# Bias table's column transfers on ScalarE's queue, x loaded first, weights scaled behind the statistics

## The chip, the cores and the metric

One Trainium2 chip, all eight cores, one program on each. The metric is the device time of the slowest core in microseconds. Cores 0 to 3 work on image 0 and cores 4 to 7 on image 1; each core repeats layer 0 for its whole image and writes a quarter of the output.

## What is computed

```python
def na2d(x, qkv_w, qkv_b, rpb, proj_w, proj_b):       # 64x64 positions, 4 heads of 32, window 7x7
    qkv = x @ qkv_w.T + qkv_b
    q, k, v = ...                                      # q scaled by 32 ** -0.5
    attn = einsum("bnhwd,bnhwijd->bnhwij", q, k[window])
    attn = softmax(attn + rpb[:, bih, biw])            # the bias depends on the place in the window
    return einsum("bnhwij,bnhwijd->bnhwd", attn, v[window]) @ proj_w.T + proj_b

# layer 0
v = _gn(x)                                             # 32 groups of 4 channels, over the image
y = _ln(na2d(_ln(v, g1, be1), ...), g2, be2) @ w1.T + bl1;  r = y + v
y = _ln(relu(_ln(r, g3, be3) @ w2.T), g4, be4) @ w3.T + bl3;  x = x + y + r
# layer 1: causal linear attention over the tokens, then a mixture of 8 experts, top 2
```

The weights are scaled by the norms' gains (g1 to g4) on the chip, the constants for the norms' shifts (be1 to be4) come from small products with the unscaled weights.

## The kernel before

The program has four stages, each a block with its own instruction list per engine; all five engines meet at a barrier at the end of each. The change is in the first. No scheduler is at work: the order on each engine is the order of the code, and engines wait for each other by named semaphores (a DMA adds 16, an instruction 1).

Stage 1, on one image of 128 channels by 4096 positions:

- **Loads.** SyncE's queue: keep (per-channel vectors, the identity, the group average and others, 329 KB), x in four parts of 512 KB (channels in partitions), then the token-major copy xT in four parts. ScalarE's queue: prep (seven 128x128 weights, 448 KB), rpb, rows and own_band.
- **Statistics.** VectorE takes `bn_stats` of x as it arrives, the mean and the square go through `groupavg` on TensorE, POOL takes the root. The scale and the shift are broadcast to 128 columns (`wide_in`, function `widen`), transposed by TensorE and copied by ScalarE into `wide_rows`.
- **Weights.** VectorE's `gain` scales w1, w3, WQ, WK, WV, and ScalarE makes W2; TensorE makes six products of one column (`wq_be` and its neighbours), centres w1 and w3, and so on. Two more columns, b1 and b3, are widened as the statistics are. VectorE's last step ahead of the loop is the column bpc.
- **The loop.** For eight blocks of 512 tokens: POOL multiplies by the wide scale (`scaled`, rT out of xT), VectorE adds the wide shift (`normalised`) and takes statistics, VectorE and ScalarE apply them, TensorE transposes into Y and makes the keys and, in groups of four slices, the values, which ScalarE copies into `vtok` (`store_v`).
- **The bias table.** SyncE stores it in memory in three steps, each waiting for the one before: a fill of `column_bias` (from `far`, a constant that POOL sets); 24 small transfers of columns of the negated rpb into it, and three large fills of `bias_table`; twelve row transfers from `column_bias` into `bias_table`. Eight loads then bring it to the tile `tab`, which VectorE waits for as its last act of the stage.
- **Values.** Nine groups of values go from `vtok` to memory by SyncE (`values_out`); one of them ahead of the tab loads and eight behind them. The second stage loads them in another layout.

Stage 2 is the neighbourhood attention; its first instruction on TensorE is a matmul of scores (L1032). In the rows, L361 are the products of values, L366 their stores, L1044 the transposes of probabilities, L190 fillers without use that keep TensorE busy.

## Time and profile before

| | us |
|---|---|
| median of three runs | 282.46 |
| the three runs | 280.89, 282.46, 282.54 |
| the profiled execution | 281.96 |
| its span, core 3, the slowest | 280.2 |
| spans of cores 0 to 7 | 276.7, 278.3, 279.6, 280.2, 279.8, 277.4, 278.6, 279.1 |
| mean granted TensorE clock | 0.951 to 0.957 |
| busy on core 3: TensorE, VectorE, ScalarE, POOL | 230.5, 202.5, 166.2, 149.7 |

The span is from the first to the last instruction of a core. Times in the rows below count from its start. A queue of an engine is written with a q: SPq are SyncE's DMA issues and ACTq those of ScalarE; the duration of such a row is the time of issuing, not of the transfer.

### The profile page before, as it was taken

How to read it: one execution, taken by the hardware profiler on the slowest of the kernel's cores; microseconds unless marked ns; L12 is line 12 of the kernel's file. 1: busy time of each engine (PE TensorE's matmuls, PEld its weight loads, DVE VectorE, ACT ScalarE, POOL GpSimd, SP SyncE). 2: the span in 40 equal slices, each digit the busy share in tenths (PEclk: the TensorE clock that was granted, in tenths of full speed). 3: DMA queues.
4: the chain of work that ended last, by engine and by line, in shares of the span. 5: the costliest groups of instructions: out<-in, count | busy, mean ns of one | idle time of the engine just before them, and what ended most of it. 6: DMA issues, size and time to landing. Idle time of an engine off the chain costs nothing. (4 is left out here: it accounts for less than half of the span.)

```text
span 280.2 us, 9098 instructions; the slowest of 8 cores (276.7 to 280.2 us)
## 1 busy us (share of the span) xinstructions
PE 230.5 (82%) x3177; PEld 171.6 (61%) x3177; DVE 202.5 (72%) x1027; ACT 166.2 (59%) x503; POOL 149.7 (53%) x195
## 2 busy tenths in 40 slices
PE   1266698639999999979999987886999976988984
PEld 1242476425878787767777775675888774855431
DVE  1669989204676898878889976786677874584995
ACT  1001598606877768675768882845788654625453
POOL 5036966607765857766685973555354460011363
PEclk9999599965899999999999999996899999999999
DMA  7958325992342323330000000000000000000002
GB/s 166 325 147 123 60 45 116 193 261 82 93 110 76 89 82 86 87 102 6 2 5 5 5 2 2 2 1 0 0 2 2 2 0 0 2 1 0 0 0 77
DMA packets 23113, 16.54 MB, mean 59 GB/s; under 512 B 4199, under 2 KB 21660, under 8 KB 23068
## 3 DMA queue, kind: packets, MB, share of 16 engines
q1 hardware_dynamic: 22912, 15.50, 23.1%
q8 instruction: 25, 0.41, 0.6%
q10 hardware_dynamic: 156, 0.46, 0.5%
q14 instruction: 20, 0.16, 0.2%
HBM read 12.11 MB, written 4.31 MB: 59 GB/s over the span
## 5 line engine op out<-in xcount | busy, mean ns | idle before, releaser
L169 POOL TENSOR_TENSOR rs<-ve,halfneg 128x4 f32<-128x4 f32 x32 | 33.0, 1030 | 51.3 <-DVE ve L161 51.0
L979 ACT ACTIVATE E<-S,smin 128x140 f32<-128x140 f32 x128 | 51.0, 401 | 13.0 <-DVE smin L917 12.2
L875 POOL TENSOR_TENSOR FR<-E,erec 128x280 f32<-128x280 f32 x64 | 41.0, 653 | 9.6 <-DVE erec L926 8.3
L917 DVE CUSTOM_DVE_ANT_0 S<-SP,tab 128x140 f32<-128x140 f32 x128 | 32.8, 294 | 11.2 <-PE SP L1032 11.2
L1044 PE MATMUL PP<-keep,FR 128*112 128x128 f32 x256 | 38.0, 284 | 3.6 <-DVE PT L906 2.2
L1044 PEld LDWEIGHTS PP<-keep,FR 128*112 128x112 f32 x256 | 27.5, 135 | 13.6 <-issue 7.2
L1032 PE MATMUL SP<-KEY,Q 32*32 32x140 f32 x1024 | 24.5, 306 | 7.3 <-PEq L380 7.3
L906 ACT ACTIVATE PT<-PP 112x512 f32<-112x512 f32 x32 | 18.9, 591 | 18.7 <-PE PP L1044 18.7
L979 ACT ACTIVATION_READ_ACCUMULATOR E<-S,smin 128x1 f32 x128 | 24.2, 189 | 0.0
L1032 PEld LDWEIGHTS SP<-KEY,Q 32*32 32x32 f32 x1024 | 14.6, 109 | 15.3 <-issue 12.8
L906 DVE COPY PT<-PP 112x512 f32<-112x512 f32 x32 | 21.9, 685 | 0.1
L1060 PE MATMUL OP<-PT,V 112*32 112x64 f32 x1024 | 17.6, 220 | 1.3 <-issue 1.3
L926 DVE RECIPROCAL erec<-esum 128x2 f32<-128x2 f32 x64 | 10.1, 158 | 10.7 <-ACT E L979 10.6
L1060 PEld LDWEIGHTS OP<-PT,V 112*32 112x32 f32 x1024 | 15.1, 110 | 4.1 <-issue 3.9
L237 ACT ACTIVATE att<-rT,nb,rs 128x128 f32<-128x128 f32 x32 | 13.6, 485 | 0.0
L1429 POOL TENSOR_TENSOR half<-prod 128x256 f32<-128x256 f32 x8 | 5.8, 726 | 13.8 <-ACT prod L1467 13.8
L538 POOL TENSOR_TENSOR trs<-tve,halfneg 128x4 f32<-128x4 f32 x8 | 8.6, 1079 | 7.4 <-DVE tve L704 7.3
L1423 POOL TENSOR_TENSOR rs<-ve,halfneg 128x4 f32<-128x4 f32 x2 | 2.0, 1008 | 19.8 <-DVE ve L1543 19.8
L573 ACT ACTIVATE yn<-rT,tnb,trs 128x128 f32<-128x128 f32 x16 | 7.0, 484 | 8.8 <-DVE tnb L711 8.8
L279 DVE SCALAR_TENSOR_TENSOR xT<-Z,rs,xT 128x128 f32<-128x128 f32 x28 | 7.9, 344 | 5.9 <-PE Z L184 4.1
L528 POOL TENSOR_TENSOR rT<-xT,wide_rows 128x512 f32<-128x512 f32 x8 | 11.4, 1426 | 1.3 <-ACT wide_rows L589 1.3
L361 PEld LDWEIGHTS VP<-WV,Y 128*112 128x112 f32 x72 | 9.4, 186 | 4.1 <-issue 3.3
(304 smaller groups left out, 598.8 us busy)
## 6 DMA issues: line engine op xcount, KB each, us to landing
V<-values SPq DMA_DIRECT2D x72, 56.0 KB
att<-in_x SPq DMA_DIRECT2D x4, 512.0 KB, 9.6
xT<-in_xt SPq DMA_DIRECT2D x4, 512.0 KB, 10.4
values<-vtok SPq DMA_DIRECT2D x9, 224.0 KB, 3.4
tab<-bias_table SPq DMA_DIRECT2D x8, 210.0 KB
bias_table<-far SPq DMA_DIRECT2D x3, 210.0 KB
EW<-in_expw SPq DMA_DIRECT2D x1, 512.0 KB
out<-oT SPq DMA_DIRECT2D x4, 128.0 KB, 1.7
```

The source lines that it names most:

```text
L169: inc(nc.gpsimd.tensor_tensor(rs[k][:, m, :], ve[k][:, m % 2, :], halfneg[:], ALU.pow), f"rs{k}")
L237: inc(nc.scalar.activation(xn[:, m % 2, tile(t)], rT[:, m, tile(t)], ACT.Identity, bias=nb[3][:, m, t:t + 1], scale=rs[3][:, m, t:t + 1]), ...
L361: ins = nc.tensor.matmul(bank[0:CHK, tile(n)], Yflat[:, j * CHK:(j + 1) * CHK], WV[:], start=True, stop=True)
L528: nc.gpsimd.tensor_tensor(tiled(rT[:, m, :]), tiled(xT[:, m, :]), wide_row("scale"), ALU.mult).then_inc(xs_ready, 1)
L875: nc.gpsimd.tensor_tensor(frames[:, g % DEEP], E[:, g % DEEP], erec[:, g % DEEP, :].unsqueeze(2).broadcast_to([P, 2, NK]), ALU.mult).then_ ...
L906: ins = nc.scalar.activation(dst, src, ACT.Copy) if on_act(g) else nc.vector.tensor_copy(dst, src)
L917: nc.vector.tensor_tensor_reduce(S[:, g % DEEP, t, :], SP[h][:, t * NK:(t + 1) * NK], tab[:, g // HEADS % 2, h, row_class(m, t), :], 1.0, ...
L926: nc.vector.reciprocal(erec[:, g % DEEP, :], esum[:, g % DEEP, :]).then_inc(rec_done, 1)
L979: nc.scalar.activation(E[:, g % DEEP, t, :], S[:, g % DEEP, t, :], ACT.Exp, bias=smin[:, g % DEEP, t:t + 1], scale=-1.0, accum_out=esum[:, ...
L1032: ins = mm(SP[h][j * NQ:(j + 1) * NQ, t * NK:(t + 1) * NK], Q[hs, m % 2, t * STRIPS + s, :], KEY[hs, r0:r0 + KR, s * QC:s * QC + KC], star ...
L1044: ins = nc.tensor.transpose(PP[g % 2][0:CHK, at:at + P], FR[:, g % DEEP, (2 * t + c) * CHK:(2 * t + c + 1) * CHK], ident)
L1060: ins = mm(OP[hs, 2 * NQ * s:2 * NQ * (s + 1)], V[:, m + c, s, hs], PT[:, (HEADS * n + h) % PTS, c, :, j * NQ:(j + 1) * NQ], start=c == 0, ...
```

## The change

Five things are moved; no computation is added or taken away.

- SyncE loads x first, then keep and prep, then half of xT, the three fills of `bias_table` together, and the other half of xT.
- The fill of `column_bias` and the 24 column transfers are issued by ScalarE. It waits for the fill and for the negated rpb (now VectorE's first instruction).
- The nine value stores all stand behind the tab loads, each waiting for its group.
- The statistics go ahead of everything else on TensorE and VectorE: scaling the weights, the six products, b1 and b3 and their widening come behind the widening of scale and shift. ScalarE's W2 comes behind its first two copies, the copy of b1 and b3 is a third one, in a bank that values use too, for which TensorE (before each group of values) and POOL (before the shifts) wait.
- TensorE has one filler instead of three ahead of its loop.

```diff
             @block.sync
             def _(sp):
-                sp.dma_start(keep[:], kept).then_inc(kept_in, 16)
                 for c in range(XPARTS):
                     ...
                     sp.dma_start(X[:, part], x[:, part]).then_inc(x_in[c], 16)
+                sp.dma_start(keep[:], kept).then_inc(kept_in, 16)
+                sp.dma_start(prep_in[:], prep).then_inc(prep_ready, 16)
...
-                values_out(sp, 0, vtok[:, 0])
                 sp.wait_ge(table_steps, TABLE_OUT)
                 ...
-                for i in range(1, groups_of(NBLK - 1)[0]):
+                for i in range(groups_of(NBLK - 1)[0]):
                     values_out(sp, i, vtok[:, i])
...
             @block.scalar
             def _(act):
-                act.dma_start(prep_in[:], prep).then_inc(prep_ready, 16)
-                act.dma_start(rpb_in[:], rpb).then_inc(prep_ready, 16)
+                act.dma_start(rpb_in[:], rpb).then_inc(small_in, 16)
                 act.dma_start(row[:], rows).then_inc(small_in, 16)
                 act.dma_start(own_band[:], own).then_inc(small_in, 16)
+                act.wait_ge(pool_set, 1)
+                act.dma_start(cdram.rearrange("c h q a k -> (c h q) (a k)"), far[0:96, 0:13 * KC]).then_inc(columns_set, 16)
+                act.wait_ge(columns_set, 16)
+                act.wait_ge(w_scaled, 1)
+                for cc, c0 in enumerate((0, QC, W - QC)):
+                    for qc in range(QC):
+                        ...
+                        act.dma_start(cdram[cc, :, qc, :, at:at + K],
+                                      rpb_neg[:, :, idx:idx + K]).then_inc(table_steps, 16)
...
+                    if n == 1:
+                        act.wait_ge(kept_in, 16)
+                        act.wait_ge(prep_ready, 16)
+                        nc.scalar.activation(W2[:], w123_in[:, 1, :], ACT.Copy, scale=vec[:, VI["g3"]:VI["g3"] + 1]).then_inc(w_scaled, 1)
...
-                warm(VP[0], 3)
+                warm(VP[0], 1)
...
                         for i in groups_of(k - 1):
+                            pe.wait_ge(wide_ready, 3)
                             wait(pe, v_stored, i - 1)
```

SyncE, from the loads to the last value store; before (`att` is where x lands):

```order
L449 DMA keep<-in_kept 128x657
L452 DMA att<-in_x 128x1024 x4
L456 DMA column_bias<-far 96x182 [waits pool_set]
L460 DMA xT<-in_xt 128x1024 x2
L470 DMA column_bias<-rpb_neg 4x13x7 [waits rpb_negated,table_steps]
L470 DMA column_bias<-rpb_neg 4x13x7 x7
L473 DMA bias_table<-far 128x420
...
L483 DMA bias_table<-column_bias 12x8x98 [waits table_steps]
L483 DMA bias_table<-column_bias 12x8x98 x11
L372 DMA values<-vtok 112x4x128 [waits v_stored]
L490 DMA tab<-bias_table 32x12x140 [waits table_steps]
```

and now:

```order
L452 DMA att<-in_x 128x1024 x4
L453 DMA keep<-in_kept 128x657
L454 DMA prep_in<-in_prep 128x896
L463 DMA xT<-in_xt 128x1024 [waits pool_set]
L463 DMA xT<-in_xt 128x1024
L460 DMA bias_table<-far 128x420 x3
L463 DMA xT<-in_xt 128x1024 x2
L470 DMA bias_table<-column_bias 12x8x98 [waits table_steps]
L470 DMA bias_table<-column_bias 12x8x98 x11
L476 DMA tab<-bias_table 32x12x140 [waits table_steps]
L476 DMA tab<-bias_table 32x12x140 x7
L373 DMA values<-vtok 112x4x128 [waits v_stored] x4
```

The small fill and the columns are gone from SyncE, and no value store stands ahead of the tab loads.

ScalarE, from its first issue to the first activation of the loop; before:

```order
L546 DMA prep_in<-in_prep 128x896
L547 DMA rpb_in<-in_rpb 4x169
L548 DMA row<-in_rows 1x384
L549 DMA own_band<-in_own 1x2
L584 ACT_TABLE_LOAD [waits prep_ready]
L584 ACTIVATE W<-prep_in,keep 128x128 [waits kept_in]
L589 ACTIVATE wide_rows<-KP 128x128 [waits wide_turned,pool_set]
L589 ACTIVATE wide_rows<-TB 128x384 [waits wide_turned]
L573 ACTIVATE yn<-rT,tnb,trs 128x128 [waits y_nb,cols_done]
```

and now:

```order
L533 DMA rpb_in<-in_rpb 4x169
L534 DMA row<-in_rows 1x384
L535 DMA own_band<-in_own 1x2
L537 DMA column_bias<-far 96x182 [waits pool_set]
L544 DMA column_bias<-rpb_neg 4x13x7 [waits w_scaled,columns_set]
L544 DMA column_bias<-rpb_neg 4x13x7 x23
L580 ACT_TABLE_LOAD
L580 ACTIVATE wide_rows<-KP1 128x128 [waits wide_turned]
L580 ACTIVATE wide_rows<-TB1 128x128 [waits wide_turned]
L586 ACTIVATE W2<-prep_in,keep 128x128 [waits prep_ready,kept_in]
L580 ACTIVATE wide_rows<-VP1 128x256 [waits wide_turned,pool_set]
```

The load of the activation table, and every activation, now stand behind 25 more issues.

TensorE, from its first product to the second centred weight; before:

```order
L747 MATMUL PREP<-keep,prep_in 128x1 [waits prep_ready,kept_in]
L748 MATMUL PREP<-keep,prep_in 128x1
L749 MATMUL PREP<-keep,prep_in 128x1
L750 MATMUL PREP<-keep,prep_in 128x1
L751 MATMUL PREP<-keep,prep_in 128x1
L752 MATMUL PREP<-keep,prep_in 128x1
L754 MATMUL KP<-mom,keep 128x2 [waits gn_mom]
L756 MATMUL PREP<-w1g,keep 128x128 [waits w_scaled]
L757 MATMUL PREP<-w3g,keep 128x128
```

and now:

```order
L747 MATMUL KP<-mom,keep 128x2 [waits gn_mom,kept_in]
L743 MATMUL KP<-keep,wide_in 128x128 [waits wide_set]
L743 MATMUL TB<-keep,wide_in 128x128 [waits wide_set]
L752 MATMUL PREP<-keep,prep_in 128x1 [waits prep_ready]
L753 MATMUL PREP<-keep,prep_in 128x1
L754 MATMUL PREP<-keep,prep_in 128x1
L755 MATMUL PREP<-keep,prep_in 128x1
L756 MATMUL PREP<-keep,prep_in 128x1
L757 MATMUL PREP<-keep,prep_in 128x1
L759 MATMUL PREP<-w1g,keep 128x128 [waits w_scaled]
L760 MATMUL PREP<-w3g,keep 128x128
```

The six products and the centred weights have moved behind the group average and the two transposes.

## Rows read from the trace of the kernel before

**Rows 1.** Page, core 3, 40 slices of 7.0 us: clock, and what the DMAs moved.

```profile
PEclk9999599965899999999999999996899999999999
...
GB/s 166 325 147 123 60 45 116 193 261 82 93 110 76 89 82 86 87 102 6 2 5 5 5 2 2 2 1 0 0 2 2 2 0 0 2 1 0 0 0 77
```

**Rows 2.** Timeline, SyncE's issues: start, duration (us), queue, line, operation, count.

```profile
3.33 0.86 SPq L456 DMA_DIRECT2D column_bias<-far  x1
...
14.27 3.01 SPq L470 DMA_DIRECT2D column_bias<-rpb_neg  x8
...
28.02 0.34 SPq L473 DMA_DIRECT2D bias_table<-far  x1
34.25 9.23 SPq L483 DMA_DIRECT2D bias_table<-column_bias  x12
...
46.04 4.13 SPq L490 DMA_DIRECT2D tab<-bias_table  x8
50.21 9.93 SPq L372 DMA_DIRECT2D values<-vtok  x8
```

**Rows 3.** SyncE's own waits: us in total, times, longest.

```profile
SPq L470 <- DMA column_bias<-far: 6.9, 1, 6.9
SPq L483 <- DMA bias_table<-far: 5.9, 1, 5.9
```

**Rows 4.** Line 380, the stage's end, on VectorE: ns, start.

```profile
L380 DVEq COMPARE_BRANCH  x1: 53/53/53, 57.1 to 57.1; - x1
```

**Rows 5.** Timeline, core 3: ScalarE's last store of values, the next stage's first matmul.

```profile
53.41 0.58 ACT L366 ACTIVATE vtok<-VP 112x512 f32<-112x512 f32 x1
...
60.90 1.96 PE L1032 MATMUL SP<-KEY,Q 32*32 32x140 f32 x64 [7.30 <-PEq L380]
```

**Rows 6.** The same two of core 2.

```profile
55.15 0.58 ACT L366 ACTIVATE vtok<-VP 112x512 f32<-112x512 f32 x1
...
61.18 1.95 PE L1032 MATMUL SP<-KEY,Q 32*32 32x140 f32 x64 [5.79 <-PEq L380]
```

**Rows 7.** Tile values, issues of stores: ns (least, middle, most), starts.

```profile
L372 SPq DMA_DIRECT2D values<-vtok x9: 304/639/1262, 43.5 to 59.5; - x9
```

**Rows 8.** Timeline of the start of the stage, core 3.

```profile
2.05 0.54 ACTq L549 DMA_DIRECT2D own_band<-in_own  x1
...
6.02 1.28 ACT L584 ACT_TABLE_LOAD   x1 [6.02 <-DMA rpb_in<-in_rpb]
...
6.08 0.56 PE L747 MATMUL PREP<-keep,prep_in 128*128 128x1 f32 x2 [6.08 <-DMA rpb_in<-in_rpb]
...
8.21 0.56 PE L752 MATMUL PREP<-keep,prep_in 128*128 128x1 f32 x2
...
12.42 2.70 DVE L621 BATCH_NORM_STATS2 stat<-att 128x6 f32<-128x512 f32 x4 [0.49 <-DMA att<-in_x]
...
16.48 0.78 PE L756 MATMUL PREP<-w1g,keep 128*128 128x128 f32 x2
...
18.16 0.22 DVE L638 COPY wide_in<-gn_bias 128x128 f32<-128x128 f32 x1
...
18.87 0.28 ACT L589 ACTIVATE wide_rows<-KP 128x128 f32<-128x128 f32 x1 [11.16 <-PE KP L760]
...
20.59 1.67 DVE L687 TENSOR_TENSOR rT<-rT,wide_rows 128x512 f32<-128x512 f32 x1 [1.06 <-POOL rT L528]
...
23.56 0.68 DVE L687 TENSOR_TENSOR rT<-rT,wide_rows 128x512 f32<-128x512 f32 x1
```

**Rows 9.** Timeline of TensorE in the second stage, core 3.

```profile
69.02 1.95 PE L1044 MATMUL PP<-keep,FR 128*112 128x128 f32 x8
...
72.94 1.09 PE L1044 MATMUL PP<-keep,FR 128*112 128x128 f32 x8
```

**Rows 10.** Windows of core 4: busy us by engine, granted clock, DMA share, GB/s.

```profile
236.00:238.00 2.00, 2.00 (x7) 1.20 (x6) 0.14 (x1) 1.44 (x3) 0.00 (x0) 0.56 0.00 0
```

More of the change, by code:

```diff
@@ L539, in _ @@
                     scaled(m + 2)
+                pool.wait_ge(wide_ready, 3)
                 for m in range(SHIFTED):
@@ L580, in store_y @@
                                              TB[m % 2][:].rearrange("p (r c) -> p r c", c=W), ACT.Copy).then_inc(y_stored, 1)
-                act.wait_ge(kept_in, 16)
-                act.wait_ge(prep_ready, PREP_IN)
-                nc.scalar.activation(W2[:], w123_in[:, 1, :], ACT.Copy, scale=vec[:, VI["g3"]:VI["g3"] + 1]).then_inc(w_scaled, 1)
-                act.wait_ge(pool_set, SET_ALL)
-                for part in (slice(0, 1), slice(1, len(WIDE))):
-                    act.wait_ge(wide_turned, part.start + 1)
+                for n, part in enumerate((slice(0, 1), slice(1, 2), slice(2, len(WIDE)))):
+                    act.wait_ge(wide_turned, n + 1)
                     nc.scalar.activation(wide_rows[:, part, :].rearrange("p k n -> p (k n)"),
-                                         (TB if part.start else KP)[1][:, part.start * P:part.stop * P],
+                                         (KP, TB, VP)[n][1][:, part.start * P:part.stop * P],
                                          ACT.Copy).then_inc(wide_ready, 1)
+                    if n == 1:
+                        act.wait_ge(kept_in, 16)
+                        act.wait_ge(prep_ready, 16)
+                        nc.scalar.activation(W2[:], w123_in[:, 1, :], ACT.Copy, scale=vec[:, VI["g3"]:VI["g3"] + 1]).then_inc(w_scaled, 1)
+                        act.wait_ge(pool_set, SET_ALL)
                 act.wait_ge(cols_done, 6)
@@ L638, in widen @@
                     nc.vector.tensor_copy(wide_in[:, n, :], column[:].broadcast_to([P, P])).then_inc(wide_set, 1)
-                dve.wait_ge(prep_made, 1)
-                plus(b3[:], w3_be, "bl3")
-                plus(b1[:], w1_be, "bl1")
                 dve.wait_ge(gn_avg, 1)
@@ L657, in _ @@
                 widen(1, gn_bias)
+                dve.wait_ge(prep_ready, 16)
+                gain(w1g[:], w123_in[:, 0, :], "g2")
+                gain(w3g[:], w123_in[:, 2, :], "g4")
+                gain(WQ[:], wqkv_in[:, 0, :], "g1", -DH ** -0.5)
+                gain(WK[:], wqkv_in[:, 1, :], "g1")
+                gain(WV[:], wqkv_in[:, 2, :], "g1")
+                dve.wait_ge(prep_made, 1)
+                plus(b3[:], w3_be, "bl3")
+                plus(b1[:], w1_be, "bl1")
+                dve.wait_ge(cols_done, 2)
+                widen(2, b1)
+                widen(3, b3)
                 nc.vector.tensor_scalar(bq[:], wq_be, vec[:, VI["bq"]:VI["bq"] + 1], -DH ** -0.5, ALU.add,
@@ L743, in _, with widened @@
                 mm = nc.tensor.matmul
+                v = lambda n: vec[:, VI[n]:VI[n] + 1]
+                def widened(n):
+                    return nc.tensor.transpose((KP, TB, VP, VP)[n][1][:, tile(n)], wide_in[:, n, :], ident)
                 pe.wait_ge(kept_in, 16)
-                pe.wait_ge(prep_ready, PREP_IN)
-                v = lambda n: vec[:, VI[n]:VI[n] + 1]
+                pe.wait_ge(gn_mom, 2)
+                mm(gsum, groupavg, mom[:], start=True, stop=True).then_inc(gn_avg, 1)
+                for n in range(2):
+                    pe.wait_ge(wide_set, n + 1)
+                    widened(n).then_inc(wide_turned, 1)
+                pe.wait_ge(prep_ready, 16)
                 mm(wq_be, wqkv_in[:, 0, :], v("be1"), start=True, stop=True)
```

64 lines of the change are left out of this document (22 added, 42 removed).

## The prediction

> **What bounds the kernel now.** I read the page first, then the order of SyncE's DMA issues, then what closes the first stage, then the start of that stage. The profiled execution took 281.96 us, of which the slowest core, core 3, spans 280.2; 1.8 us lie around the span, and the median of the three times, 282.46, is 0.5 above the profiled one.
>
> The first stage (statistics, normalisation, keys, values, bias table) ends at a barrier of all engines. The page shows two things near it: TensorE's granted clock is at half (1.2 of 2.4 GHz) about slices 8 to 10, and the DMA engines carry most where nothing computes [rows 1]. On core 3 ScalarE's last store of values ends at 53.99, and the next stage's first matmul starts at 60.90 [rows 5]: 6.9 us in which only transfers run. Two chains end there. SyncE issues the tab loads from 46.04, then the remaining eight value stores up to 60.14 [rows 2]. VectorE waits for the tab loads until 57.1 [rows 4]. So both hang on how late SyncE gets to the table. Going back: the row transfers start at 34.25, after 5.9 us of waiting for the last fill of the bias table, issued at 28.02; the column transfers start only at 14.27, after 6.9 us for the small fill issued at 3.33, which sits behind x in the same queue [rows 2, 3]. No engine before 54 waits for the table: its lateness costs only the gap.
>
> **The table's new path.** The 24 column transfers leave SyncE for ScalarE, and the fill ahead of them too. ScalarE issued four loads by 2.59, the last in 0.54 [rows 8]; the three small ones without prep's end near 2.2, then comes the fill. A store to memory landed 2.5 us after its issue (the last row transfer, 43.48, to the first tab load, 46.04) to 5.9 (the last table fill) [rows 2, 3]; as x is loading beside it I take 4: the fill is in at 6.2. Eight columns took 3.01 [rows 2]; the second and third eight were somewhat slower, so I take 9.6 for 24, and 13 as the upper end (24 at 0.54). The columns are issued by 15.8 and landed by about 18. SyncE meanwhile queues x, keep, prep, half of xT, the three table fills, the rest of xT. The fills have 2.8 + 1.0 MB ahead of them; at the 246 GB/s that slices 0 and 1 average [rows 1] that is 15.6 us, from 2 on; the fills' 0.63 MB are slow, 123 and 60 GB/s in slices 3 and 4, where most of them went; at 100 that is 6.3 more. They land at 24. Rows from 24 instead of 34.25; then 9.2 of issue, 2.5 to landing and 4.1 for the tab issues, the spacing of before [rows 2]: SyncE is free at 40, and the table is in at about 47 (57.1 less 10). By 54 that leaves 7 us of slack, so the table's own uncertainty costs nothing. The value stores then follow ScalarE one by one, and the last needs its ordinary issue only.
>
> **The end of the stage.** Last store of values, 0.64 for the issue (the middle of the nine [rows 7]), 0.76 from SyncE's last issue to the first matmul (60.14 to 60.90): 1.4 instead of 6.9 on core 3, a gain of 5.5. The rest of the cores have less gap to lose, since those whose x arrives late compute later: on core 2 the store ends at 55.73 and the next stage starts at 61.18 [rows 6], a gain of 4.05. By the same reading of all eight cores (last store plus 1.4) the longest span left is core 2's: 279.6 less 4.05. The slowest core goes from 280.2 to 275.6, so this term is **-4.6**, not -5.5.
>
> **The start of the stage: x first, scaling later.** keep and prep (0.33 + 0.45 MB) no longer go ahead of or beside x. At 246 GB/s that is 3.1 us; the bounds are 0.4 (one issue less ahead of x) and 3.5. The statistics of the last parts start at 12.42 after a short wait [rows 8], so they follow x. keep, behind x, costs 1.3 and arrives before the statistics need it. The broadcast of gn_bias then ends at 15.3 instead of 18.38.
>
> What used to lie ahead of the statistics now lies behind that: on VectorE five scalings (about 1.0), two adds and two broadcasts; on TensorE six products, 6.08 to 8.77, 2.7 us [rows 8]. They are in series: two transposes (0.7), six products (2.7), adds and broadcasts (0.6), then what was there before, the two centred products (1.2 [rows 8]), copies and the last column, in part overlapped, 1.9 together. 5.9 us after 15.3 is 21.2 for VectorE's first normalised block, against 20.59 before. The scalings are hidden under the six products; without that cover they would add 1.0.
>
> ScalarE has its own way to that point. Its columns end at 15.8, and the activation table load, 1.28 at 6.02 before, in idle time [rows 8], now follows them, with no wait of its own: free at 17.1. The copies of the wide rows start there instead of at 18.87; queued behind them is W2, on which the centred products now hang too: in all 3.4 us from ScalarE's being free to the first block, 20.5. This is below 21.2 by 0.7; every us of ScalarE beyond 17.8 costs one. The Trainium skill, in ScalarE: Activation LUTs, section What ACT_TABLE_LOAD costs, adds a drain of 1.38 us to a load of 1.28 us. The trace shows the next activation 1.30 after the load's start and no drain; by the page the sum would be 0.7 worse.
>
> VectorE's first block took 1.67, while POOL scaled its second block beside it, and 0.68 where POOL stood still [rows 8]. POOL starts its two blocks at about 17.4 and is done before 21.2, so 1.0 comes back. Start term: 0.6 - 1.0 = **-0.4**, with the bounds -1.5 and, if x gains only 0.4, +2.3. The loop behind it keeps its order and its time: from the first block on it goes on VectorE. TensorE has one filler instead of three after its preparation; the clock may fall earlier than the half clock of slice 4 [rows 1], under a VectorE that is busy anyway. I take nothing for it; some transposes doubled would cost under 1. The new waits on wide_ready (TensorE before values, POOL before the shifts) are met 10 us ahead.
>
> **The clock after the gap.** In the gap before the second stage the clock fell to half and stayed there until about 72 (slices 8 to 10 [rows 1]). In that time TensorE ran without pause: eight transposes 1.95 against 1.09 later, for instance [rows 9]. The groups from 60.90 to 72.29 sum to some 12 us, and to some 7.2 at the durations at full clock: 4.8 is the most to be had, zero the least. With a gap of 1.8 us the nearest row is the 1.9 us gap at 235: on core 3 the clock stays up through it (slice 33) [rows 1], on cores 1, 4, 6 and 7 it falls, about 3 us long (0.56 in core 4's row) [rows 10]. Half of 4.8, **-2.4**, since half the cores should keep the clock and the others lose a shorter piece.
>
> **Sum.** -4.6 - 0.4 - 2.4 = -7.4 on the slowest core. Against the profiled execution 274.6, against the median **275.1**.
>
> **Rivals.**
> First, ScalarE's issues are slower than SyncE's, or the fill arrives late behind x all the same. For it: x fills all 16 engines until 14 or so [rows 1], and the last parts of x, issued by 3.3, were there only after 12. Against it: prep's 0.45 MB, in ScalarE's queue, were there by 6.0 under the same load [rows 8]. With the fill at 9 and 24 issues at 0.45 ScalarE is free at 21; 3.2 are lost of 7.4: 278.3. The Trainium skill, in DMA: Bandwidth & Descriptors, section Issuing engines are not separate DMA queues, says that DMAs of different issuers run on the same 16 engines and interleave, and that several issuers save only the time of issuing. By that rule the fill takes its turn between x's packets, and prep's arrival agrees with it.
>
> Second, the clock is no better than before, in the short gap or by thin work behind it: 277.5. For it, four cores of eight at 235.
>
> Third, the clock stays up everywhere and x comes 3.5 earlier: 4.6 + 0.8 + 4.2 gives 272.9.
>
> Fourth, **slower**: ScalarE is the bound of the whole stage. One mechanism: the fill lands as late as it did, at 14.2 or later, and 24 issues and the table load stand between it and the wide rows, so nobody normalises. Price: 14.2 + 9.6 + 1.3 + 3.4 = 28.5 for the first block instead of 21.2; 7.3 lost, and each us later one more. It decides from a fill at about 14: from there all of the 7.4 is eaten; at 17 it is 285.2. Only x ahead of it could do that, and x itself comes earlier.
>
> Fifth, the change doesn't do what it says: the fills of the bias table, behind 3.8 MB, land no earlier than before (34), so rows and tab stay where they are, 282. It would need fill transfers at a third of the rate I took.
>
> **Chances.** The forecast, 273.5 to 277, 0.50; the first 0.17; the second 0.14; the third 0.09; the fourth 0.04; the fifth, with small losses that eat most of the gain, 0.06. The range takes the forecast and the first three: 272 to 280. A measurement of this kernel tells about 1% from no change, 279.6 to 285.3 here. Faster by over 1%: the forecast, second, third and most of the first, 0.86. Within: 0.11. Slower: 0.03, the far part of the fourth.
>
> **What would show it.** In the changed kernel: the fill's wait on ScalarE ends at 6 to 7, its last column is issued by 16; the first row transfer on SyncE at 20 to 26; the last value store is SyncE's last issue, right behind ScalarE's last store; the gap before the next stage is 1.5 to 2 us on every core; VectorE's first block starts at 20.5 to 22 and takes 0.7. TensorE's clock at 56 to 70 tells whether the third term came. I am wrong if ScalarE's wide rows come after 19, or if the table is still what the barrier waits for.

## The result

| | us |
|---|---|
| before, median of 14 runs | 282.12 (280.43 to 293.56) |
| after, median of 14 runs | 283.91 (282.32 to 301.41) |
| ratio after to before, 95% interval | 1.0069 (1.0036 to 1.0101) |
| profiled execution of after, its span (core 1) | 284.68, 282.9 |
| spans of cores 0 to 7 | 282.2, 282.9, 275.5, 280.5, 279.6, 280.4, 281.4, 280.0 |
| mean granted TensorE clock | 0.974 to 0.993 |

The forecast was 275.1 us, 272 to 280: 7.4 us faster. The kernel became 1.9 us slower, so the forecast missed by 9 us and its range does not hold the result. Within 1% of before had the chance 0.11.

In some executions the cores of a die run at a lower clock throughout; all ratios here leave those executions out, times of single executions are of the others, and where a kernel had few others I give instead the median span of the cores whose mean clock stayed above 0.94 (the cores' median).

### The profile page after: what moved, and what is told of

Read it like the earlier page. It is cut to its first block and busy times, and to the rows that moved or that the text cites. A ratio compares the mean times of both kernels' runs of the same rounds, so it can differ in the third digit from the quotient of the medians.

```text
span 282.9 us, 9099 instructions; the slowest of 8 cores (275.5 to 282.9 us)
## 1 busy us (share of the span) xinstructions
PE 225.5 (80%) x3173; PEld 168.4 (60%) x3173; DVE 201.8 (71%) x1027; ACT 166.4 (59%) x504; POOL 150.2 (53%) x195
## 5 line engine op out<-in xcount | busy, mean ns | idle before, releaser
L1046 PEld LDWEIGHTS PP<-keep,FR 128*112 128x112 f32 x256 | 26.7, 133 | 13.9 <-issue 7.3
L908 ACT ACTIVATE PT<-PP 112x512 f32<-112x512 f32 x32 | 18.9, 592 | 16.9 <-PE PP L1046 16.7
L1034 PE MATMUL SP<-KEY,Q 32*32 32x140 f32 x1024 | 23.0, 287 | 1.9 <-PEq L381 1.1
L514 POOL TENSOR_TENSOR rT<-xT,wide_rows 128x512 f32<-128x512 f32 x8 | 11.2, 1411 | 15.1 <-ACT wide_rows L580 15.1
L1034 PEld LDWEIGHTS SP<-KEY,Q 32*32 32x32 f32 x1024 | 13.8, 103 | 8.9 <-issue 6.5
L580 ACT ACT_TABLE_LOAD x1 | 1.3, 1283 | 28.9 <-issue 28.9
L928 DVE RECIPROCAL erec<-esum 128x2 f32<-128x2 f32 x64 | 10.2, 160 | 9.1 <-ACT E L981 8.9
L524 POOL TENSOR_TENSOR trs<-tve,halfneg 128x4 f32<-128x4 f32 x8 | 9.2, 1146 | 7.3 <-DVE tve L700 7.1
L159 DVE BATCH_NORM_AGGREGATE mvs<-bn 128x2 f32<-128x6 f32 x128 | 11.8, 156 | 0.0
## 6 DMA issues: line engine op xcount, KB each, us to landing
xT<-in_xt SPq DMA_DIRECT2D x4, 512.0 KB, 14.8
```

The source lines that it names most:

```text
L159: inc(nc.vector.bn_aggr(mvs[k][:, d, t, :], bn[k][:, d, t, :]), f"mv{k}")
L514: nc.gpsimd.tensor_tensor(tiled(rT[:, m, :]), tiled(xT[:, m, :]), wide_row("scale"), ALU.mult).then_inc(xs_ready, 1)
L908: ins = nc.scalar.activation(dst, src, ACT.Copy) if on_act(g) else nc.vector.tensor_copy(dst, src)
L928: nc.vector.reciprocal(erec[:, g % DEEP, :], esum[:, g % DEEP, :]).then_inc(rec_done, 1)
L1034: ins = mm(SP[h][j * NQ:(j + 1) * NQ, t * NK:(t + 1) * NK], Q[hs, m % 2, t * STRIPS + s, :], KEY[hs, r0:r0 + KR, s * QC:s * QC + KC], star ...
L1046: ins = nc.tensor.transpose(PP[g % 2][0:CHK, at:at + P], FR[:, g % DEEP, (2 * t + c) * CHK:(2 * t + c + 1) * CHK], ident)
```

## The profile after

First the page of core 1, whose lines answer to [rows 1] (slices of 7.07 us, TensorE's busy tenths added).

```profile
PE   0040639797999999999999997977999967898994
...
PEclk9999999999999999999999999995999999999987
...
GB/s 194 281 286 50 13 47 129 242 77 134 84 122 83 83 86 83 83 138 11 2 5 6 3 2 2 2 1 0 1 3 0 0 2 0 3 0 0 1 0 75
```

The half clock of slices 8 to 10 is gone. But in slice 3 (21 to 28 us) TensorE does nothing, and the DMA engines move only 50 GB/s, falling to 13 in the next. Where little computes and little is loaded, look for an engine that issues. The timeline of the start of the stage says who, in the places of [rows 2] and [rows 8]:

```profile
1.99 0.33 ACTq L537 DMA_DIRECT2D column_bias<-far  x1
...
10.17 2.47 DVE L610 BATCH_NORM_STATS2 stat<-att 128x6 f32<-128x512 f32 x4 [0.70 <-DMA att<-in_x]
10.37 18.50 ACTq L544 DMA_DIRECT2D column_bias<-rpb_neg  x24
...
15.82 0.22 DVE L627 COPY wide_in<-gn_bias 128x128 f32<-128x128 f32 x1
...
18.43 0.57 PE L757 MATMUL PREP<-keep,prep_in 128*128 128x1 f32 x2
...
28.91 1.28 ACT L580 ACT_TABLE_LOAD   x1 [28.91 <-issue]
30.20 0.28 ACT L580 ACTIVATE wide_rows<-KP 128x128 f32<-128x128 f32 x1
...
30.98 0.80 PE L759 MATMUL PREP<-w1g,keep 128*128 128x128 f32 x2 [11.99 <-ACT W L586]
...
32.25 0.29 DVE L661 COPY w1c<-PREP 128x128 f32<-128x128 f32 x1 [12.27 <-PE PREP L760]
```

The scale and shift are ready at 16.0 and the six products at 19.0, both about as forecast. ScalarE, which must copy them, issues column transfers until 28.9. The table load and the copies follow; TensorE has waited 12.0 us for W2 by then, VectorE 12.3 for TensorE. On core 2 the 24 issues took 13.82 us in place of 18.50, and its second stage starts at 61.8, 4.4 us ahead of core 1's; its span is 275.5 us instead of 280 to 283, with 3 us of the difference to core 1 behind that start.

The end of the stage on core 1, against [rows 2, 5]:

```profile
44.05 4.01 SPq L476 DMA_DIRECT2D tab<-bias_table  x8
48.10 17.73 SPq L373 DMA_DIRECT2D values<-vtok  x9
...
64.92 0.58 ACT L367 ACTIVATE vtok<-VP 112x512 f32<-112x512 f32 x1
...
66.25 1.25 PE L1034 MATMUL SP<-KEY,Q 32*32 32x140 f32 x64 [1.08 <-PEq L381]
...
69.30 0.73 PE L1034 MATMUL SP<-KEY,Q 32*32 32x140 f32 x32 [0.61 <-DVE smin L919]
```

ScalarE's last store of values ends at 65.50 and the next stage starts 0.75 us later, where before it took 4.9 on this core and 6.9 on core 3. It opens with 64 score matmuls in 1.25 us, where [rows 5] has 1.96.

Put side by side, medians over the eight cores of one profiled execution each (us; the last three columns are experiments, below):

| | before | after | columns on SyncE | fillers only | values ahead |
|---|---|---|---|---|---|
| first block's shift added | 23.2 | 33.4 | 22.1 | 23.6 | 23.1 |
| last store of values ends | 55.0 | 65.3 | 53.9 | 55.2 | 55.1 |
| from there to the next stage | 5.5 | 0.8 | 4.4 | 4.7 | 2.6 |
| next stage starts | 60.3 | 66.1 | 58.3 | 60.3 | 57.6 |
| from there to the core's end | 218.4 | 215.1 | 217.4 | 214.9 | 214.6 |

After against before: 10.2 lost at the start, 4.7 gained in the gap, 3.3 gained behind it. That leaves 2.2, and the ratio says 1.9. The loop between the first two rows takes 31.8 us in either kernel.

## The experiments

The theory after reading the traces: ScalarE's issues of tiny transfers cost more while another queue has the DMA engines full, and ScalarE is needed at 16 us. Rivals: the late fill is the cost; the late table load is; the weights behind the statistics are.

**Everything but the move to ScalarE.** Fill and columns go back to SyncE, the fill behind prep_in, the columns behind the last part of xT.

```diff
+                sp.dma_start(cdram.rearrange("c h q a k -> (c h q) (a k)"), far[0:96, 0:13 * KC]).then_inc(columns_set, 16)
                 for c in range(XTPARTS):
                     ...
+                sp.wait_ge(columns_set, 16)
+                sp.wait_ge(w_scaled, 1)
+                for cc, c0 in enumerate((0, QC, W - QC)):
+                    for qc in range(QC):
+                        ...
+                        sp.dma_start(cdram[cc, :, qc, :, at:at + K],
+                                      rpb_neg[:, :, idx:idx + K]).then_inc(table_steps, 16)
...
             def _(act):
                 ...
-                act.dma_start(cdram.rearrange("c h q a k -> (c h q) (a k)"), far[0:96, 0:13 * KC]).then_inc(columns_set, 16)
-                act.wait_ge(columns_set, 16)
-                act.wait_ge(w_scaled, 1)
-                for cc, c0 in enumerate((0, QC, W - QC)):
-                    ...
```

> The changed kernel, with the fill of column_bias and its 24 column transfers issued by SyncE again (the fill behind prep, the columns behind the last part of xT); everything else stays as changed. Theory A, ScalarE's queue is what the stage waits for: ScalarE is free from the start, VectorE's first normalised block starts at about 21.5 instead of 32 to 33.5, the next stage at 55 to 57 instead of 61.8 to 66.9, and the time falls to 273 to 277, a ratio to before of 0.97 to 0.98. Theory B, the moved scalings and products delay the loop: first block at 28 or later, time at 281 to 284. Theory C, the 24 issues are slow wherever they are and the table becomes late: the first block at 21.5, but the next stage starts only after 60, time 280 or more.

Two executions took 278.54 and 280.34 us (before on that chip 279.62 and 280.25), too few for a ratio and not the 273 to 277 expected; the cores' median is 275.0 against 276.8. The same kernel again:

> The same kernel as the one with fill and columns issued by SyncE, for a ratio: everything of after but the move to ScalarE. Its cores' spans were 274.8 us in the middle against 276.8 of before: with the start at 21.5 us and the gap still 2 to 5 us on most cores, a ratio of 0.990 to 0.995. If the move to ScalarE is not what costs, it is 1.005, as after.

Ratio 0.9917 (0.9867 to 0.9967), cores' median 276.1 against 278.7. The first block's shift is added at 22.1, 1.1 us earlier than before and 11.3 earlier than in after. So the move to ScalarE is the loss, and x first with the weights behind it is a small gain. But the gap has come back to 4.4 us. Core 1 of the second run; the last two lines are SyncE's waits for stores of values (us in total, times, longest) and the nine issues (ns: least, middle, most):

```profile
15.52 14.23 SPq L472 DMA_DIRECT2D column_bias<-rpb_neg  x24
32.29 9.23 SPq L479 DMA_DIRECT2D bias_table<-column_bias  x12
43.36 5.20 SPq L485 DMA_DIRECT2D tab<-bias_table  x8
48.60 10.07 SPq L373 DMA_DIRECT2D values<-vtok  x9
...
53.68 0.59 ACT L367 ACTIVATE vtok<-VP 112x512 f32<-112x512 f32 x1
...
59.09 1.95 PE L1033 MATMUL SP<-KEY,Q 32*32 32x140 f32 x64 [5.16 <-PEq L381]
...
SPq L67 <- DMA values<-vtok: 3.0, 5, 2.0
...
L373 SPq DMA_DIRECT2D values<-vtok x9: 305/550/1386, 48.6 to 58.3; - x9
```

SyncE too needs 0.59 us for a column behind its own xT and table fills, and then 10.07 us for nine value stores. Not all of that is issuing: `values_out` lets a store wait until the one four places ahead of it has landed, and 3.0 of the 10.07 us are this wait. It ends 4.4 us behind ScalarE's last store.

**What the issue price hangs on.** SyncE holds the table fills and half of xT (1.6 MB) until the columns have landed:

```diff
                     if c == 2:
+                        sp.wait_ge(table_steps, 16 * 3 * QC)
                         for n in range(3):
```

> The changed kernel, but SyncE holds back the three fills of bias_table and the second half of xT until the 24 columns have landed. It asks why 24 issues on ScalarE took 13.8 to 18.6 us. Theory A1, they are slowed by the transfers of the other queue that fill the DMA engines: with nothing of SyncE's left after about 17, the issues behind that cost 0.4 each, the 24 take 10 to 13, and ScalarE is free at 22 to 24, 4 to 6 us earlier; the time falls by 2 to 5 below the changed kernel, unless the fills then land late. Theory A2, an issue on ScalarE costs what it costs (0.77 on average): the 24 still take 17 to 18.6 and the time is that of the changed kernel.

The first block's shift is added at 26.9, so 6.5 us of the 10.2 come back; the 24 issues took 9.8 to 14.0 us on the eight cores. One execution took 277.18 us, the cores' median is 274.2 against 276.8.

> The same kernel as the one in which SyncE holds the table fills and half of xT until the 24 columns have landed, for a ratio: everything of after, ScalarE's issues included, with 1.6 MB fewer queued while they run. Its first block started at 25 to 27 us, 5 to 8 us ahead of after's, its second stage opened 1.1 us behind the stores and at the full clock: cores at 274.2 us against 276.8, a ratio of 0.988 to 0.993. If what else is queued has no part in the price of ScalarE's issues, it is that of after, 1.005, or worse.

Its ratio of 1.013 says nothing of the change, since four cores stood at a clock near 0.92 in both executions behind it; the cores' median is 274.6 against 278.7 of before. The ratio expected of the whole kernel isn't shown; that the cores are 4 us shorter is.

**The fill alone.** SyncE waits for the fill before it loads anything:

```diff
             def _(sp):
+                sp.wait_ge(columns_set, 16)
                 for c in range(XPARTS):
```

> After, with SyncE waiting for the fill of the column table (ScalarE's, 68 KB) ahead of the loads of x, so that nothing else is in flight. It says what the landing of the fill is made of: it took 8.4 us in after, issued at 2.0 us in the midst of x's 2 MB. If it waits for x's bytes, it lands here in 2 to 3 us, at about 4.5; if the time is its own, at 9 to 10. The columns still wait for rpb_neg and are then issued while x fills the DMA engines: if the issue price follows what the engines have queued, they take 0.6 to 0.8 us each again. x comes 3 us later, and with it all behind it, so the kernel is not faster than after.

After first, then this kernel, both core 1, the tile `column_bias`: issues in ns (least, middle, most), first and last start; the last line is that of the fill, the only one whose landing is recorded.

```profile
L544 ACTq DMA_DIRECT2D column_bias<-rpb_neg x24: 269/422/2957, 10.4 to 28.5; - x24
...
L537 ACTq DMA_DIRECT2D column_bias<-far x1: 333/333/333, 2.0 to 2.0; - x1
...
DMA to landing us min/median/max: 8.4/8.4/8.4
```

```profile
L545 ACTq DMA_DIRECT2D column_bias<-rpb_neg x24: 287/590/3910, 4.2 to 29.2; - x24
...
L538 ACTq DMA_DIRECT2D column_bias<-far x1: 333/333/333, 2.0 to 2.0; - x1
...
DMA to landing us min/median/max: 1.8/1.8/1.8
```

Alone the fill lands in 1.8 us; behind x it takes 8.4 and lands 0.2 us behind the last part of x (VectorE's wait for that ended at 10.17). So its lateness is x's bytes. But starting the columns at 4.2 in place of 10.4 gained nothing: they lasted 25.4 us and ended at 29.6. x and all behind it come some 3 us later here, so this is no pure trial of the fill; it shows that an early fill doesn't free ScalarE while the bulk is still to be moved. The cores' median is 282.1 (before 277.8).

After's 24 issues on core 1 again, from the timeline in windows of 4 us (start, us, count; a piece at a window's edge stands in both), and then the windows themselves (last two numbers: share of the DMA engines, GB/s):

```profile
10.37 1.77 ACTq L544 DMA_DIRECT2D column_bias<-rpb_neg  x3
...
11.25 7.55 ACTq L544 DMA_DIRECT2D column_bias<-rpb_neg  x7
...
15.84 4.65 ACTq L544 DMA_DIRECT2D column_bias<-rpb_neg  x2
...
18.82 6.05 ACTq L544 DMA_DIRECT2D column_bias<-rpb_neg  x5
...
23.59 4.48 ACTq L544 DMA_DIRECT2D column_bias<-rpb_neg  x9
```

```profile
8.00:12.00 4.00, 0.00 (x0) 0.00 (x0) 3.30 (x7) 0.00 (x0) 0.00 (x0) 1.00 1.01 342
12.00:16.00 4.00, 0.60 (x3) 0.54 (x3) 2.27 (x13) 0.00 (x0) 0.56 (x1) 1.00 0.91 254
16.00:20.00 4.00, 3.00 (x14) 2.91 (x14) 1.93 (x14) 0.00 (x0) 0.00 (x0) 1.00 1.09 283
20.00:24.00 4.00, 0.00 (x0) 0.00 (x0) 0.00 (x0) 0.00 (x0) 0.00 (x0) 1.00 0.50 144
24.00:28.00 4.00, 0.00 (x0) 0.00 (x0) 0.00 (x0) 0.00 (x0) 0.00 (x0) 1.00 0.08 8
```

With the engines full, an issue takes 1.1 us (7 in 7.55), then 2.3 (2 in 4.65); once they are idle 0.5 and less. The bytes are the same 1.4 KB each.

But full engines don't make the price by themselves. The second and third eight of the kernel before, core 3 (the first is in [rows 2]), and windows around the three:

```profile
18.18 3.12 SPq L470 DMA_DIRECT2D column_bias<-rpb_neg  x8
...
24.05 3.93 SPq L470 DMA_DIRECT2D column_bias<-rpb_neg  x8
```

```profile
14.00:18.00 4.00, 1.97 (x8) 1.67 (x8) 2.80 (x14) 0.00 (x0) 0.56 (x1) 1.00 0.41 147
18.00:22.00 4.00, 3.80 (x13) 2.22 (x13) 2.66 (x11) 0.66 (x2) 2.49 (x2) 1.00 0.82 135
24.00:28.00 4.00, 1.74 (x5) 0.67 (x4) 3.93 (x18) 0.88 (x2) 3.90 (x4) 0.94 0.86 114
```

At shares of 0.82 and 0.86 an issue cost 0.39 and 0.49 us there. Two things differ from after: only one fill and one part of xT (0.7 MB) were queued ahead of such an eight, where after starts its train with some 3.5 MB on SyncE's queue, and no train was longer than eight. In after the first eight issues took 4.9 to 5.6 us over the eight cores, numbers 9 to 14 took 4.6 to 9.4, the last ten 3.7 to 4.0. With the fill first, the first eight took 3.2 to 4.1 and the next six 11.7 to 14.1. A column is 52 packets of 28 bytes, so the traces also show how many columns are issued and not yet moved: in after never more than about ten, and all but one of core 1's issues over 1 us start with seven to nine in that state. A limit on how far an issuer gets ahead of its transfers would fit that, with the bulk setting how fast they are moved; but the same bulk with trains of eight was not run, so the share of each isn't shown.

**Half the columns on each queue.** From here on ScalarE issues the even columns and SyncE the odd ones, and a one-column activation ahead of ScalarE's wait brings the table load to 2.3 or 2.4 us. Three places for SyncE's half: behind everything, behind half of xT with the fills and the rest held, ahead of all of xT.

```diff
                 for c in range(XTPARTS):
                     if c == 2:
+                        sp.wait_ge(columns_set, 16)
+                        sp.wait_ge(w_scaled, 1)
+                        for cc, c0 in enumerate((0, QC, W - QC)):
+                            for qc in range(1, QC, 2):
+                                ...
+                                sp.dma_start(cdram[cc, :, qc, :, at:at + K],
+                                              rpb_neg[:, :, idx:idx + K]).then_inc(table_steps, 16)
                         for n in range(3):
...
             def _(act):
                 ...
+                nc.scalar.activation(early[:], halfneg[:, 0:1], ACT.Copy)
...
-                    for qc in range(QC):
+                    for qc in range(0, QC, 2):
```

> As the split kernel, but without the hold: SyncE queues xT and the last table fills at once, as in after, and its twelve columns follow behind. ScalarE issues only twelve. If each of its issues costs 0.74 us while SyncE's transfers fill the DMA engines (17.6 us for 24 in after), twelve take 9 us, ScalarE is free at 20 us and the first block starts at 22 to 23 us; at the quiet price of 0.39 us it is free at 15.5. Span 273 to 275.

> After, with the 24 column transfers halved between two queues (the even ones on ScalarE, the odd ones on SyncE), with SyncE holding the last table fills and the second half of xT until its twelve are issued, and with a one-column activation ahead of ScalarE's wait for the fill, so that its table load runs at 2 us instead of behind the columns. If the start of after is late because ScalarE stands in its issues, ScalarE is free at 11 + 12 x 0.45 = 16.4 us, the first block's VectorE work starts near 21.5 us (33 in after), the twelve row transfers start near 25 us, tab is issued by 39 us, the values keep up with the stores, and the second stage's first matmul stands 0.75 to 1.5 us behind the last store of vtok, at 55 to 56 us: spans near 271 us, 5 to 7 us below the kernel before. If the fill is what is late (it lands at 9 to 12 us), ScalarE is free no earlier than 18 us and the first block starts at 22 to 23. The rival, that the second stage's start is limited by the issue of the values themselves (1.25 us each with SyncE), gives a start of 58 us and a span of 274.

> As the split kernel, but SyncE issues its twelve columns ahead of all four parts of xT, so that only x, keep and prep_in are queued ahead of the columns. If the transfers queued by SyncE are what slows the fill and ScalarE's issues, the fill lands earlier than 11 us (6.2 at the best) and the twelve issues take 0.39 us each, 4.7 us; the price is that xT lands later, and GpSimd's product for the first block (17.6 us before) waits for it: first block at 21 to 24 us. If the landing of the fill is a cost of its own (68 KB to memory as 96 rows), it stays at 9 to 12 us and this kernel is no faster than the split one, or 1 to 2 us slower.

Twelve columns on ScalarE took 11.2 to 12.5 us with nothing held, 6.9 to 8.2 with the rest held, 4.8 to 6.0 with xT held too: one knob, three prices, in the expected order. The train is of twelve in all three, so the knob is what SyncE has queued. The first block's shift is added at 26.0, 22.8 and 29.4; in the last kernel xT is what is late, since VectorE waits 5.9 us for POOL's product of the first block on core 1. Ratios: the held one 0.9934 (0.9899 to 0.9968), the lean one 0.9943 (0.9924 to 0.9962); the first has only two executions, 279.49 and 279.86 us, and a cores' median of 273.8 against 277.9 (the held one 275.3), with five of its cores at the full clock behind the gap, 1.3 us in the middle. I had expected 0.975 to 0.982 of the held one. Its rows started at 30.5, not 25, and its gap was 2.7 us, with half the clock behind it on six cores.

The early table load by itself:

```diff
+                act.wait_ge(pool_set, 2)
+                nc.scalar.activation(early[:], halfneg[:, 0:1], ACT.Copy)
```

> The changed kernel plus one activation of one column between the fill's issue and the wait for it, so that the activation table is loaded at about 3 us and not behind the columns. If ScalarE is the path, all of 1.3 us comes back: ScalarE free 1.3 earlier, ratio to the changed kernel about 0.995. If something else ends the wait for the first block, nothing changes. A drain of more than 0.1 us behind the load is not expected.

The first wide row then starts 0.05 us behind the last issue in place of 1.3, but the issues took 14.8 to 18.9 us, much as in after. The first block's shift is added at 31.6, 1.8 us earlier than in after, and the cores' median is 278.6 against 276.8 of before. The load's place is worth its own 1.3 us; it isn't the cause.

**The clock behind the gap, alone.** The kernel before, with more fillers at the stage's end, eight of them and then six:

```diff
-                warm(TB[0])
+                warm(TB[0], 6)
```

> The kernel before, with eight fillers instead of one at the end of the first stage on TensorE, so that it works through the gap and nothing else changes. Only the clock term: granted clock 1.00 from 54 to 72 instead of 0.50 from 58 to 72. Theory A, the half clock in the second stage's start costs 2.4 to 4.8: time 277.5 to 279.7, ratio 0.983 to 0.991. Theory B, the start of that stage is bound by the chain between VectorE and ScalarE and not by TensorE: below 1 us, ratio above 0.997. The fillers end at about 60.6, ahead of the barrier; if they run past it the time is longer by that.

With eight the fillers ran until 60.4 on core 1 and held up the next stage (starting at 61.0). No execution is left for a time; the cores' median is 276.4 against 276.8. Six was the fair test:

> The kernel before with six filler matmuls at the end of the first stage where it has one (12 matmul records in place of 2, some 0.44 us each), so that TensorE works on to about 59 us, up to the second stage's start at 60. Nothing else changes; the gap stays as long. If the clock term of the prediction is right, the second stage opens at the full clock (32 instructions of L1032 take 0.73 us, not 1.19) and the kernel is 2.4 us faster, within 0 to 4.8. If the faster opening is waited away by what VectorE does there, it is within 1 us of before.

Ratio 0.9897 (0.9864 to 0.9930): 2.9 us, 2.0 to 3.8; the cores' median, 275.2 against 277.9, agrees. TensorE of core 3, against [rows 5]:

```profile
53.60 5.34 PE L190 MATMUL TB<-keep 128*128 128x512 f32 x12
59.62 1.25 PE L1032 MATMUL SP<-KEY,Q 32*32 32x140 f32 x64 [0.68 <-PEq L380]
...
62.66 0.73 PE L1032 MATMUL SP<-KEY,Q 32*32 32x140 f32 x32 [0.61 <-DVE smin L917]
```

The next stage starts no earlier in the middle (60.3), yet the way from there to the end is 3.5 us shorter. Core 4's fillers ended 2.7 us ahead of the start, and it alone had the half clock again (32 matmuls in 1.19 us).

**Why the gap stays when the start is on time.** Four kernels.

> As the split kernel, but SyncE issues its twelve columns and the last table fills ahead of the second, third and fourth part of xT, in place of between the second and the third. In the split kernel the twelve row transfers waited for the table fills, which were issued near 18 us and landed at 30, behind 1 MB of xT; here they land near 26, so rows, tab and the values all come 3 to 4 us earlier, and the second stage starts 0.8 to 1.5 us behind the last store of vtok, near 55.5 us, in place of 57 to 58. Then its opening runs at the full clock too, and the kernel is 3 to 5 us faster than the split one (275 to 276 us against a before of 281.8). If the later parts of xT come too late, VectorE's work waits in the third or fourth block, and it is no faster than the split kernel.

Here `if c == 2` became `if c == 1`. It fell out otherwise: on seven cores the rows came at 28.2 to 30.9, little earlier than in the split kernel, and POOL waited for the second part of xT until 30.8 (6.3 us on core 1), so the loop took 36.0 us in place of 31.8, and SyncE kept up: a gap of 0.8, from a start at 59.3. Core 4 alone got its rows at 23.2; there the second stage started at 54.7 and the span was 270.1, which is what the expectation described. Cores' median 274.0 against 277.8, two executions (278.77, 280.01).

> The kernel with the earlier table fills, with three fillers in place of one. Where its gap is under 1.5 us already, the fillers change nothing, within 1 us; where a core's gap is longer, they save up to 3 us: 274 to 276 us.

0.9884 (0.9820 to 0.9948), 278.62 to 279.46 us and not the 274 to 276 expected. The fillers ended 0.30 us ahead of the start on all eight cores, and on core 1 the gap was 1.7 us where the kernel without them had 0.8: they had become what the stage waited for.

> The split kernel (whose second stage still starts 2 to 4 us behind the last store of vtok and opens at half clock on five of eight cores) with five filler matmuls at the end of the first stage in place of one, which fill TensorE up to about 57 us. If the half clock at the opening is what the split kernel still pays, it is 2 to 3 us faster, near 276.5 us; if not, the same as the split kernel.

0.9825 (0.9702 to 0.9948), from two executions, 275.69 and 279.46; every core opened the second stage at the full clock. Last, with three values moved ahead of tab and four fillers:

```diff
+                for i in range(3):
+                    values_out(sp, i, vtok[:, i])
                 sp.wait_ge(table_steps, TABLE_OUT)
                 ...
-                for i in range(groups_of(NBLK - 1)[0]):
+                for i in range(3, groups_of(NBLK - 1)[0]):
```

> The split kernel with SyncE issuing the first three of the values between the row transfers and its wait for them, where it idles 1.5 us, in place of behind tab, and with four fillers at the stage's end. In the split kernel the second stage started at 57 to 58 us, 2.3 to 4.4 us behind the last store of vtok, because SyncE issued the nine values from 46.5 us on at 1.1 us each. If that issue is what bounds the start, it comes 1.5 to 2 us earlier, 56 us, and the opening runs at the full clock: 275.5 to 276.5 us against a before of 282, ratio 0.978 to 0.982. If the landing of the last values bounds it, the start stays at 57.5 and the ratio is 0.982 to 0.986.

Ratio 0.9781 (0.9681 to 0.9880), 275.08 to 278.95 us; cores' median 272.9 against 278.7. It is the lowest ratio here, clear of before and after, but its interval overlaps that of five fillers alone, so what the moved values add isn't shown by the times. SyncE of core 0:

```profile
30.65 9.24 SPq L479 DMA_DIRECT2D bias_table<-column_bias  x12
39.94 1.62 SPq L373 DMA_DIRECT2D values<-vtok  x3
42.12 5.07 SPq L487 DMA_DIRECT2D tab<-bias_table  x8
47.24 8.74 SPq L373 DMA_DIRECT2D values<-vtok  x6
```

The three values fill 1.6 of the 2.2 us between rows and tab. SyncE's last value is out at 56.3 in the middle, where the split kernel had 57.1; the stage starts only at 57.6, because the fillers now end later than that (0.30 us ahead of it). So SyncE's row of value stores, its issues and its waits for landing together, was the bound, for 0.8 us and not the 1.5 to 2 expected; the fillers have become the next one. On this core the six stores still hold 2.3 us of that wait.

## Why the prediction was wrong

**The step that failed** is the second of "The table's new path": "the fill is in at 6.2", "I take 9.6 for 24", so ScalarE is free at 17.1. It was free at 30.2 on core 1. The limit that I had worked out myself was 17.8, with one us lost for each beyond. Of the 13.1 us, 4.2 are the fill and 8.9 the issues; in the fill kernel, without the first, the second grew and ended no earlier, with x 3 us later. The 9.6 came from SyncE's eight in 3.01 us [rows 2], and was low even for the kernel before, whose three eights add up to 10.1 on core 3; my upper bound of 13, 0.54 each, came from ScalarE's own_band [rows 8], one issue at 2 us. It wasn't busy engines that these rows lacked, since two of the eights ran at shares of 0.82 and 0.86. No row of before has a train of more than eight, or more than 0.7 MB queued ahead of one. I priced transfers as waiting for each other and took the issue for fixed.

The Trainium skill, in DMA: Bandwidth & Descriptors, section Issuing engines are not separate DMA queues, says that issuing from several engines "will only save the time on the sequencer it takes to initiate the DMA, which is usually small relative to the DMA itself". The trace agrees that the transfers share the engines, since the fill landed with x's end; the turns between x's packets that I read into this rule did not bring it home at 6.2. But the time of initiating isn't small here: up to 2.96 us for 1.4 KB on core 1, 18.5 for the train.

**Rivals.** The first rival named both causes and was right in kind; its price, 3.2 us, was a third of the real one, because it allowed 0.45 us for an issue. What it set against the late fill, prep's arrival by 6.0, was of a load that ScalarE issued at 0.74, ahead of x. The fourth described what happened, ScalarE as the bound of the whole stage, with the first block at 28.5; it came at 33.0. I gave it 0.04 because I let it hang on the fill landing at 14, with issues still at 9.6. In terms of the issues it decides much sooner: ScalarE free at 17.8 + 7.4 = 25.2, less 1.3 for the load and the fill at 6.2, is 17.7 us for 24, 0.74 each; with the fill where it was, at 10.4, it is 0.56.

**The start term, the rest of it, held in its sum.** The first block took 0.69 us as forecast, and with the columns on SyncE it was done at 22.1, 1.1 us earlier than before (0.4 forecast). The parts were smaller than forecast: gn_bias ended 2.7 us earlier there than before (medians 16.6 and 19.3; 3.1 forecast; 16.0 on core 1 of after, 18.1 on core 3), and the first block then started only 0.1 us earlier, so the work moved behind the statistics took 2.6 us of it back (3.7 forecast). The gain that stayed is POOL's 1.0.

**The end term** came out at 4.7 in after (4.6 forecast), but not for my reason. The table was not in by 47: tab was issued until 48.1 (50.2 in [rows 2]), and only because the stage itself lasted 10 us longer did SyncE keep up. "Rows from 24" and "SyncE is free at 40" failed: the rows came at 30.7 to 32.5 in after (core 2: 26.4), behind the columns, and at 30.5 in the split kernel, behind the table fills. "0.64 for the issue" of a value was right as the price of one (0.55 in the middle with the columns on SyncE), but nine in a row took 10 us there, four of them 1.0 to 1.4 each and 3.0 us waiting for stores four places ahead to land, a wait for which the forecast has no term. Measured with the start repaired, the term is a gap of 4.4 in place of 5.5, worth 1.1 rather than 4.6, and with the columns split and values ahead of tab 2.9.

**The clock term** was right in kind and near in size: 2.4 forecast, 2.9 measured by itself (2.0 to 3.8), 3.3 in after's cores. Part of that is luck. I took half of 4.8, since half of the cores should keep the clock; all eight kept it, and what it brought is 3.3, not 4.8. It depends on the gap, as the prediction said: with the columns on SyncE (the execution of the table) TensorE's gaps were 3.3 to 5.4 us, and all eight cores ran at half clock at the opening or within 2 us of it.

**The sum** of -7.4 was therefore off by 10.6 at the start, and would have been off by about 3.5 at the end, had the start been on time. The best kernel's 0.978, 6.2 us on that chip's 282.6, comes near the 7.4, but with the columns elsewhere, the values in two places and fillers that keep the clock in place of a short gap; the plan as it stood, with the columns back on SyncE, was worth 0.8%.

Left open: what makes an issue slow, whether room in a queue (which the count of columns not yet moved favours) or a generator that both issuers share, and what the length of the train and the bulk beside it each cost. That SyncE pays as well behind its own transfers (0.59) fits both. Why the table fills of 210 KB take some 12 us to land in the split kernel wasn't tried apart either.

## What to carry to other kernels

An issue of a small DMA has no fixed price: take it from a row with a train as long and as much queued ahead as there will be (busy engines alone aren't enough), and if there is none, count with several times the quiet one. Do not put a long train of small transfers on an engine that computes while another queue loads in bulk; splitting the train, holding the bulk or keeping it on the idle engine each gave back 6.5 us or more of the 10.2. And when a wait is removed, ask of the queue behind it how long its own issues and their own waits take in a row; when only the clock behind a gap costs, a few fillers buy it back without touching the gap, as long as they end before the next stage could start.

## What the runs showed of the hardware

- The price of issuing the same 1.4 KB transfer lay between 0.27 and 2.96 us on core 1 of after (up to 3.91 with the fill first): high where the DMA engines' share was near 1.0 with megabytes queued, low where it was under 0.1. In the kernel before it was 0.39 and 0.49 at shares of 0.82 and 0.86, in trains of eight behind 0.7 MB.
- A 68 KB fill from one queue landed in 1.8 us alone and in 8.4 us beside 2 MB queued by another engine 1 us earlier, at the same time as that load's end.
- ACT_TABLE_LOAD took 1.28 us at 2.3, 6.0 and 28.9 us alike; the activation behind it started 1.29 us after its start.
- In after the clock stayed up on all eight cores through a gap of TensorE of 1.1 to 1.2 us. In the split kernel the two cores with gaps of 2.3 and 2.4 us opened the second stage at the full clock, the six with 2.8 to 4.4 opened or soon fell to half. The gap alone doesn't decide: with the columns on SyncE one core opened at half behind 2.1 us, and in the kernel with nothing held one fell to half 1.5 us into the stage behind 1.4. In the kernel before, where TensorE's gaps were 4.4 to 7.3 us, the half clock cost 3.5 us of a core's span, read from the kernel with six fillers.
